# TensorE transposes before the first data arrives, and half of each normalised tile on ScalarE, in a graph-attention and ternary feed-forward kernel

### Which function is being tuned?

```python
N, E, D, H = 384, 12672, 1024, 16
h = layernorm(x)                                  # x: 384 x 1024, fp32
q, k, v = h @ wq.T + bq, h @ wk.T + bk, h @ wv.T + bv
q2, k2, v2 = q @ wiq.T + biq, k @ wik.T + bik, v @ wiv.T + biv   # then split in 16 heads of 64
mask = full((N, N), -inf).at[src, dst].set(softplus(w)[edge_type - 1])   # diagonal filled where unset
attn = softmax(q2 @ k2.T / 8 + mask)
x = x + (attn @ v2) @ wo.T + bo
Wq1, Wq2 = ternary(W1), ternary(W2)               # round(W / mean|W|) clipped to -1, 0, 1
x = x + relu(layernorm(x) @ Wq1.T + b1) @ Wq2.T + b2       # hidden size 4096
```

### What was edited?

TensorE runs 60 transposes of the 128 x 128 identity into bank 0 as soon as the identity is there, ahead of the transposes of the normalised tiles. VectorE normalises only the first half of each tile; ScalarE does the second half, as scale * x + shift, with the shift made by one more small VectorE instruction. The first tile of x is fetched ahead of the edge weights. ScalarE's split of the second weight slab and a small exponential (with the table load that comes with it) move behind the eight copies of the banks. GpSimd's split of the first slab waits for the three halves of VectorE alone.

```diff
+WARM = 60
-        ln_s = sb("ln_s", [P, 6, NT], F32)
+        ln_s = sb("ln_s", [P, 7, NT], F32)
+        h_by_act, shift_made = sem("h_by_act"), sem("shift_made")
         @block.sync
         def _(sp):
+            sp.dma_start(xs[:, 0], x[0:P]).then_inc(x_in[0], 16)
             sp.dma_start(ew[:], edge_w.partition_broadcast(P)).then_inc(ew_in, 16)
-            for n in range(NT):
+            for n in range(1, NT):
                 sp.dma_start(xs[:, n], x[n * P:(n + 1) * P]).then_inc(x_in[n], 16)
...
-            pool.wait_ge(h_made, 2 * NT)
+            pool.wait_ge(h_made, NT)
             pool.wait_ge(w_hi_made, 1)
             g.tensor_tensor(w_lo[:, 0], raw[:, 0], w_hi[:, 0].bitcast(F32), ALU.subtract).then_inc(w_lo_made, 1)
...
             split(0)
-            a.activation(ew_s[:, 3], ew_s[:, 0], ACT.Exp, scale=-1.0)
+            eng.wait_ge(shift_made, 1)
+            for n in range(NT):
+                at = slice(D // 2, D)
+                a.activation(stream[:, n, at], xs[:, n, at], ACT.Identity, bias=ln_s[:, 6, n:n + 1],
+                             scale=ln_s[:, 5, n:n + 1]).then_inc(h_by_act, 1)
             for ko in range(KO):
-                if ko == KO // 2:
-                    split(1)
                 eng.wait_ge(ln_turned, ko + 1)
                 a.activation(hT_hi[:, ko], bank[ko][:, 0:N], ACT.Copy).then_inc(ln_hi, 1)
+            split(1)
+            a.activation(ew_s[:, 3], ew_s[:, 0], ACT.Exp, scale=-1.0)
...
             scales(0, slice(0, NT))
-            for half in range(2):
-                for n in range(NT):
-                    normalized(stream, n, half, h_made)
+            v.scalar_tensor_tensor(out=ln_s[:, 6], in0=mv[:, :, 0], scalar=-1.0, in1=ln_s[:, 5], op0=ALU.mult,
+                                   op1=ALU.mult).then_inc(shift_made, 1)
+            for n in range(NT):
+                normalized(stream, n, 0, h_made)
             edge_keys()
...
-                    dve.wait_ge(h_made, 2 * NT)
+                    dve.wait_ge(h_by_act, NT)
...
+            for _ in range(WARM):
+                t_.transpose(bank[0][:, 0:P], ident[:], ident[:])
             for half in range(2):
                 for n in range(NT):
-                    pe.wait_ge(h_made, NT * half + n + 1)
+                    pe.wait_ge((h_made, h_by_act)[half], n + 1)
```

### What did one profiled run look like?

The page is one execution under the profiler, slowest core; times in us unless marked ns, Lnnn a source line. Parts: engine busy times, 40 slices in busy tenths (PEclk is TensorE's granted clock), DMA queues, the critical chain, the costliest instruction groups (busy, mean ns, idle before and its releaser), DMA issues.

```text
span 514.5 us, 8169 instructions
## 1 busy us (share of the span) xinstructions
PE 470.3 (91%) x2611; PEld 363.8 (71%) x2611; DVE 343.1 (67%) x804; ACT 317.4 (62%) x547; POOL 200.1 (39%) x171
## 2 busy tenths in 40 slices
PE   0999899999996569999999989889999999999992
PEld 0999899998886458989898768765555555555550
DVE  4988666766635497878878686677576756565642
ACT  7525778876656147777887853155656565656551
POOL 4678777777776117545545630001011000000001
PEclk9999999999999669999999999999999999999997
DMA  7996999999984933554464263016756565656513
GB/s 280 353 380 234 391 367 376 391 362 365 344 320 157 358 126 94 194 204 146 184 243 166 90 239 124 0 43 204 240 185 217 188 217 180 216 190 219 185 41 122
DMA packets 38564, 114.93 MB, mean 223 GB/s; under 512 B 7238, under 2 KB 12172, under 8 KB 38540
## 3 DMA queue, kind: packets, MB, share of 16 engines
q1 hardware_dynamic: 35372, 114.59, 62.5%
q0 software_dynamic: 3168, 0.06, 0.5%
HBM read 109.41 MB, written 5.21 MB: 223 GB/s over the span
## 4 chain that ended last, share of the span: by engine, by line
PE 58%; DMA 14%; issue 8%; DVE 8%; POOL 6%; ACT 3%; SPq 1%; POOLq 0%; ACTq 0%
PE bank L1307 16%; PE bank L1340 16%; DMA mask_table<-value,cell 8%; PE bank L1113 6%; POOL mask_table L448 6%; PE bank L1114 5%; PE bank L1115 5%; DMA stream<-in_ffn_slabs 3%; PE bank L1222 3%; PE bank L1233 3%; PE bank L1250 3%; DMA hT_lo<-mask_table 1%; DVE w_lo L780 1%; DVE mask_n L894 1%; DMA rows_i<-in_edge_rows 1%
## 5 line engine op out<-in xcount | busy, mean ns | idle before, releaser
L448 POOL DMA_INDIRECT mask_table<-value,cell x99 | 110.5, 1116 | 32.6 <-issue 28.3
L980 DVE SCALAR_TENSOR_TENSOR tern<-stream,thr,sgn 128x1024 f16<-128x1024 f32 x64 | 79.5, 1280 | 20.2 <-PE bank L1340 18.5
L1307 PE MATMUL bank<-h_hi,tern 128*128 128x384 f16 (+2 forms) x272 | 83.6, 317 | 2.5 <-DVE h_lo L1047 2.5
L1307 PE MATMUL bank<-h_lo,tern 128*128 128x384 f16 (+2 forms) x272 | 83.6, 317 | 0.0
L552 ACT ACTIVATE stream<-stream 128x1024 f32<-128x1024 f32 x64 | 67.6, 1058 | 21.0 <-DMA stream<-in_ffn_slabs 20.5
L579 ACT ACTIVATE sgn<-stream,thr 128x1024 f16<-128x1024 f32 x64 | 69.8, 1133 | 2.4 <-DVE thr L970 2.4
L1113 PE MATMUL bank<-hT_hi,w_hi 128*128 128x384 f32 x184 | 61.7, 335 | 1.5 <-DVE w_lo L780 1.4
L1115 PE MATMUL bank<-hT_hi,w_lo 128*128 128x384 f32 x184 | 61.5, 334 | 0.0
L1114 PE MATMUL bank<-hT_lo,w_hi 128*128 128x384 f32 x184 | 61.5, 334 | 0.0
L1340 PE MATMUL bank<-tern,act_hi 128*128 128x512 f16 x192 | 57.3, 379 | 1.1 <-DVE act_lo L1078 1.1
L599 ACT ACTIVATE probs<-probs,sm 128x384 f32<-128x384 f32 x48 | 29.2, 610 | 47.0 <-DVE sm L908 46.1
(11 more groups left out here) (164 smaller groups left out, 1002.3 us busy)
## 6 DMA issues: line engine op xcount, KB each, us to landing
stream<-in_ffn_slabs SPq DMA_DIRECT2D x128, 512.0 KB, 4.3
raw<-in_w_slabs SPq DMA_DIRECT2D x56, 512.0 KB, 5.3
probs<-key_scratch SPq DMA_DIRECT2D x11, 576.0 KB, 7.3
mask_table<-zeros SPq DMA_DIRECT2D x5, 576.0 KB, 8.3
mask_table<-value,cell POOLq DMA_INDIRECT x99, 5.6
xs<-in_x SPq DMA_DIRECT2D x3, 512.0 KB, 4.8
out<-xs SPq DMA_DIRECT2D x6, 256.0 KB, 2.2
hT_hi<-mask_table SPq DMA_DIRECT2D x4, 192.0 KB, 2.7
```

The costliest lines, as they stand in the source:

```text
L448: g.indirect_dma_start(out=tables[t], out_offset=bass.IndirectOffsetOnAxis(ap=cell[:, c:c + 1], axis=0), in_=value[:, c:c + 1], in_offset= ...
L980: v.scalar_tensor_tensor(out=tern[:, m, u], in0=stream[:, 2 * m + u], scalar=thr[:, m:m + 1], in1=sgn[:, m, u], op0=ALU.is_gt, op1=ALU.min ...
L1307: ins = t_.matmul(bank[BANK_HID + u][:, at], tern[:, 0, u, ko * P:(ko + 1) * P], h[:, ko, at], start=(ko == 0 and part == 0), stop=(ko == ...
```

### How long did it take before?

| | before |
|---|---|
| median of 3 runs | 513.99 us (513.33 to 514.36) |
| profiled execution, own time | 516.26 us |
| its span | 514.5 us |
| PE busy | 470.3 us (91%) |
| VectorE (DVE) busy | 343.1 us (67%) |
| ScalarE (ACT) busy | 317.4 us (62%) |
| GpSimd (POOL) busy | 200.1 us (39%) |

### Faster or slower?

The kernel now needs 0.53% more time.

The changed kernel takes 517.33 us, the median of 15 runs (514.42 to 520.56), against 514.13 us for 15 runs of the kernel before (512.98 to 515.47). The ratio that was estimated from these runs is 1.0053 with a 95% interval of 1.003 to 1.0076 (the quotient of the two medians is 1.0062), so the change costs about 0.5%.

A forecast was written before the change was run, and what follows sets the result against it. The prediction took the chain of 99 scatters up to 164 us as setting the end: 1.4 us gained by 22 us, about 1.0 us lost in the DMA queue, 0.4 us left, giving 513.6 us, between 512.2 and 514.8.

The forecast's parts named there:

- a lead of 1.4 us: First 22 us: tile halves shared by two engines bring first cell addresses near 20.2 us instead of 21.6, first scatter 1.4 us earlier.
- identity transposes that might last past 12 us: TensorE's start, slower case: with the table load they hold up ScalarE, slabs and cells by 1.5 us, giving 515.5 us.
- the table load moved ahead of the third slab's split: ScalarE's start, slower case: exponential's 1.28 us table load, with long identity transposes, costs 1.5 us, giving 515.5 us.
- a slower outcome: Whole kernel slower, strongest way being ScalarE, slabs and cells held up by 1.5 us, 515.5 us; chance 0.13.
- The shorter start: First 21 us: 1.4 us of VectorE work goes, and the transposes end near 15 us instead of 16.8.
- the 99 scatters and the tables read back from them: Up to 164 us: the scatter chain sets the end, its tables gate the first softmax; TensorE waits there, its lead worth nothing.
- The term for the DMA queue: Before 61 us: full DMA engines take back about 1.0 us of the lead; if it passes whole, 512.5 us.

### Why was the prediction wrong?

The prediction was 513.6 us, between 512.2 and 514.8, with no change beyond 0.2% as the likeliest outcome. The kernel took 517.33 us against 514.13, a ratio of 1.0053 (1.003 to 1.0076). In what follows each kernel is compared with runs of the old kernel taken beside it, so the old kernel's median is 514.13, 515.15 or 514.75 us.

**The main cause.** The sync engine now fetches x's first tile of 512 KB ahead of the edge weights, a 2 KB transfer that is broadcast to 128 partitions. With this reordering alone in the old kernel the time rose by 0.45% (517.62 us against 515.15, 0.22 to 0.67%). With the rest of the change and the old order it was 0.25% below the old kernel (514.01 us against 515.15, interval 0.5% to 0.0% faster). When the small transfer went first, the tile behind it moved slowly until 3.5 us (89 GB/s), and then about 400 GB/s were reached; in second place it left the DMA engines nearly empty, at 9 GB/s for 399 GB/s between 3.5 and 5 us, as the last number of these two rows shows (first before, then after; busy times of PE, PEld, DVE, ACT, POOL, clock, DMA share, GB/s):

```profile
3.50:5.00 1.50, 0.00 (x0) 0.00 (x0) 0.00 (x0) 1.27 (x3) 0.79 (x2) 1.00 0.97 399
```
```profile
3.50:5.00 1.50, 1.50 (x9) 1.50 (x8) 0.00 (x0) 0.00 (x0) 0.79 (x2) 1.00 0.09 9
```

By 10 us they had moved 2.05 MB instead of 2.71 MB. x's second tile came 2.0 us later, the normalising started 3.1 us later and the first scatter too (25.76 us for 22.70).

**The step that failed first: the fetch order had no term in the sum.** The prediction said that the first cell addresses, and with them the first scatter, would come 1.4 us earlier, from shorter work on VectorE and ScalarE, and never priced the moved transfer. The trace of before held the warning. ScalarE takes its work in order, and its first instruction waited for the edge weights (1.61 us of waiting, until 3.68 us); from there it worked without a pause to 0.27 us before its square root on the variances, which the normalising needs. VectorE stood idle until 6.57 us for x's second tile. So neither transfer could come much later without delaying the normalising. The measured term is a loss of 3.1 us at the first scatter in place of a lead of 1.4 us.

**Which half of the lateness counts: either is enough.** In the changed kernel VectorE's statistics were done at 12.55 us (10.15 before). Of these 2.4 us, 2.0 are the late second tile, and 0.4 are a wait for the edge rows, which came late too and which VectorE needs ahead of the third tile. ScalarE's square root ran at 13.42 us (10.44 before), 0.6 us later than these statistics alone would have had it:

```profile
13.42 0.20 ACT L531 ACTIVATE ln_s<-ln_s 128x3 f32<-128x3 f32 x1
```

The row names no wait, because ScalarE was busy right up to it: from the late edge weights on it did the same list of work as before, which takes 6.5 us, from 6.89 us to 13.4. So the late weights by themselves account for the whole 3.0 us, and the late tiles would have cost 2.4 us without them. Two runs show each half. With the edge weights first and on time (3.62 us), but a second copy of them fetched between x's first and second tile, the statistics set the pace, and the kernel took 517.37 us against 514.75, 0.55% slower (0.35 to 0.75%). With the changed kernel's edge weights fetched by ScalarE's own queue, the second tile was only 1.1 us late, but the weights came at 6.51 us and ScalarE's list ended the wait at 13.04 us; the kernel took 517.01 us against 514.75, 0.48% slower (0.25 to 0.70%). No run had late weights with all tiles on time.

**Where the prediction looked for the danger.** It named identity transposes that might last past 12 us and the table load moved ahead of the third slab's split, together 1.5 us. The identity transposes took 8.60 us and were over at 10.27 us, within the 9.5 to 13 us that was said. Without them the changed kernel stayed slow (517.23 us against 515.15, 0.39% slower, 0.18 to 0.60%), and added alone to the old kernel they cost nothing (513.75 us against 515.15, from 0.4% faster to 0.03% slower). The length of the transposes was right, and beside the point: the prediction did give a slower outcome a chance, but for a reason that the runs do not bear out.

**The shorter start did not come either.** The prediction had 1.4 us of normalising go and TensorE's transposes of the tiles end near 15 us. With the rest of the change and the old fetch order they ended at 17.2 us (16.8 before), and the first scatter came at 23.08 us, against 22.70 us. Three things took the lead away. First, the normalising began 0.8 us later (12.33 us for 11.49): x's second tile came 0.4 us later in this execution (6.97 us), and VectorE waited another 0.4 us for the edge rows; why they were later with the same fetch order was not traced. Second, VectorE does need 1.4 us less (1.46 us for 2.83), but ScalarE's three halves take 2.23 us:

```profile
12.45 2.23 ACT L544 ACTIVATE stream<-xs,ln_s 128x512 f32<-128x512 f32 x3
```

The normalising as a whole lasted from 12.33 to 14.68 us, 2.35 us, so sharing it saved 0.5 us and not 1.4. Third, TensorE, after 2.53 us without work, needed 4.30 us for the 24 transposes. The granted clock of that kernel, in the stretch from 13 to 15 us (length, PE, PEld, DVE, ACT, POOL, clock, DMA share, GB/s), goes with it:

```profile
13.00:15.00 2.00, 2.00 (x10) 2.00 (x11) 0.95 (x3) 1.68 (x3) 1.13 (x1) 0.50 0.44 157
```

The clock is at half, 1.2 GHz; it had read 1.00 until 12 us, and fell in the pause. With the identity transposes alone added to the old kernel the pause was 1.32 us, the clock stayed at 1.00, which is 2.4 GHz, and the 24 transposes took 2.94 us:

```profile
13.00:15.00 2.00, 2.00 (x20) 1.85 (x20) 1.97 (x6) 1.72 (x6) 0.26 (x1) 1.00 0.98 157
```

The Trainium skill, "TensorE: Matmul & The Clock Gate", section "What's actually happening", says that the throttled state is the default and that activity releases it. The trace agrees in the lengths: of the changed kernel's 60 identity transposes, 9 ran between 2 and 3.5 us, 9 between 3.5 and 5, and 35 between 6.5 and 10. The length of the pause alone does not tell the clock, though: with the edge weights in ScalarE's queue the pause was 4.59 us, and the clock still read 1.00 when the transposes began at 14.78 us and fell in the stretch from 15 to 16 us (0.77), with TensorE at work. In the kernel with the identity transposes alone the first cell addresses did come earlier (20.97 us for 21.59), but the first scatter did not (23.23 us), because GpSimd's preparation of the values came last.

**What held.** The prediction had the 99 scatters and the tables read back from them set the end, with TensorE waiting for the masks. The last column below is the time from the start of VectorE's merging of the last tables to the end of the span. In all eight kernels it is the same, 337.5 to 337.7 us, while the merging starts anywhere between 174.8 and 179.3 us. So what is lost ahead of that merge is lost at the end:

| kernel | first scatter, us | last scatter, us | last tables merged from, us | span, us | span less merge, us |
|---|---|---|---|---|---|
| before | 22.70 | 163.09 | 177.04 | 514.5 | 337.5 |
| after | 25.76 | 165.60 | 177.55 | 515.1 | 337.6 |
| old kernel, tile fetched first | 25.30 | 165.69 | 179.00 | 516.6 | 337.6 |
| changed, edge weights first | 23.08 | 162.93 | 177.32 | 514.9 | 337.6 |
| changed, no identity transposes | 25.28 | 164.23 | 176.34 | 514.0 | 337.7 |
| old kernel, identity transposes | 23.23 | 162.29 | 174.81 | 512.5 | 337.7 |
| old kernel, small transfer between tiles | 25.04 | 166.40 | 179.32 | 517.0 | 337.7 |
| changed, edge weights by ScalarE | 25.06 | 163.87 | 176.91 | 514.5 | 337.6 |

The row that is meant by the merge, in before:

```profile
177.04 1.21 DVE L894 COPY_PREDICATED mask_n<-hT_hi 128x384 f32<-128x384 int32 x2 [4.60 <-DMA hT_lo<-mask_table]
```

The five kernels whose first scatter comes after 25 us are all slower in their medians, by 0.39 to 0.55%, which is 2.0 to 2.8 us for a first scatter 2.3 to 3.1 us later; the two others, at 23.1 and 23.2 us, are not slower than before.

**The term for the DMA queue.** The prediction expected the full queue between 22 and 61 us to take back 1.0 us of a lead of 1.4 us. No kernel here had an earlier first scatter, so this term was not tested. A shift of about 3 us to later went through for the most part, by the medians. In the single traces it is blurred: the last scatter comes 0.8 to 3.3 us later in the five slower kernels, and from the last scatter to the merge it takes 12.0 to 14.4 us, a spread about as large as the effect. That is how the two profiled spans can differ by 0.6 us and the medians by 3.2 us, and why two of the slower kernels have spans (514.0 and 514.5 us) no longer than that of before.

**What stays open.** Why the small transfer is slow beside a large one and empties the engines is not shown. It writes 16 bytes to each of 128 partitions, all from the same 16 bytes of DRAM; no run separates the short packets from the repeated source address, or from the transfer's place between two large ones. The order alone costs 0.45% and the rest of the change gives 0.25%, which would make 0.2% together; the whole measured 0.53%, with a lower bound of 0.3%. The intervals of the parts are wide enough for that, but nothing here shows whether the parts add. The gain of the rest, with the upper bound of its ratio at 1.0, is not certain, and its source was not traced.

### What carries over to other kernels?

A change that moves one DMA issue in the first microseconds has to be priced like any other: find in the trace who waits for the moved transfer, and who waits for the ones behind it, and how much each of them has to spare. Here a small broadcast transfer was cheap ahead of the first large one and dear behind or beside it. The bytes moved in a fixed stretch (here 2.71 against 2.05 MB by 10 us) show a stretch of nearly idle DMA engines at once. When work is shared between two engines, the saving is counted to the end of the slower one. In these runs work that warms TensorE up made the real transposes faster when the pause behind it was 1.32 us and not when it was 2.53 us, and in neither case was a gain in the kernel's time settled.

### What did the runs show of the hardware?

- A transfer of 2 KB, 16 bytes to each of 128 partitions, took 2.8 to 2.9 us to land when it was first, 5.1 to 5.6 us when it stood behind a 512 KB tile in its queue (four kernels), and 5.7 us when it was issued in another queue at the same time as the tile. In the slowest stretch of 1.5 us read for each of the four, the sixteen engines moved 9, 20, 61 and 67 GB/s; with two queues they moved 148 to 170 GB/s for 3 us. In the kernel before they reached 399 GB/s from 3.5 us on.
- A second queue did not help. The Trainium skill, "DMA: Bandwidth & Descriptors", section "Issuing engines are not separate DMA queues", says that transfers issued by different engines run on the same 16 DMA engines and interleave there. The trace agrees: the weights landed at 6.5 us and x's second tile at 7.70 us, where before they had come at 3.7 and 6.57 us.
- In the kernel before, the granted clock reads 1.00 from the start of the trace, but the weight loads of the first 24 transposes (from 12.2 us) lasted 230 ns in the median, and those of the same kind at 330 us 141 ns. The lengths of the instructions tell more than the recorded clock there (engine, operation, tiles, count; shortest, median and longest in ns; first and last start in us):

```profile
L1108 PEld LDWEIGHTS bank<-ident,stream x24: 138/230/231, 12.2 to 16.4; 128*128 128x128 f32 x24
```
```profile
L1296 PEld LDWEIGHTS bank<-ident,raw x24: 138/141/144, 329.6 to 338.9; 128*128 128x128 f32 x24
```
